# Landing wait in the first layer's gather, a ring of four in segment max, and a GpSimd release in adjacency

## The diff under test

In `middle`, GpSimd waits before group n for the landing of group n - 1, where it waited for that of group n - 4. In `segment_max` the ring holds four turns, all indices are copied at once before the gathers, the loop of GpSimd is unrolled, GpSimd itself waits for the slot that ScalarE has emptied, and TensorE and ScalarE loop over four turns in place of two. In `adjacency` the table is stored as two rows; TensorE loads 8 values per turn, and GpSimd loads the 8 eviction counts, waits for each and raises a semaphore that TensorE waits for.

```diff
-            nc.vector.tensor_scalar(m.table[:, :, 0], tmp_i[:, :], float(P), None, ALU.mult)
-            nc.vector.tensor_scalar(m.table[:, :, 1], slot_i[:, :], 1.0, None, ALU.add)
+            nc.vector.tensor_scalar(m.table[:, 0, :], tmp_i[:, :], float(P), None, ALU.mult)
+            nc.vector.tensor_scalar(m.table[:, 1, :], slot_i[:, :], 1.0, None, ALU.add)
...
+        @block.gpsimd
+        def _(pool):
+            def turn(q, h):
+                n = 2 * q + h
+                _, cleared_by = nc.values_load_multi_w_load_instructions(
+                    m.table[0:1, 1, bass.ds(n * BT, BT)], engines=[mybir.EngineType.Pool], min_val=0,
+                    max_val=(NB - 1) * (WIDTH_SLOTS + 1), skip_runtime_bounds_check_because=COUNTED)
+                for j in range(BT):
+                    pool.wait_ge(evac, cleared_by[j] & 511)
+                    pool.sem_inc(freed, 1)
+
+            batches(pool, total, 1, 1, turn)
...
-                    m.table[0:1, bass.ds(n * BT, BT), :].rearrange("o t k -> o (t k)"), engines=[mybir.EngineType.PE], min_val=0,
+                    m.table[0:1, 0, bass.ds(n * BT, BT)], engines=[mybir.EngineType.PE], min_val=0,
...
-                    pe.wait_ge(evac, at[2 * j + 1] & 511)
+                    pe.wait_ge(freed, n * BT + j + 1)
                     for k in range(3):
-                        last = nc.tensor.matmul(sums[:, bass.ds(at[2 * j], P)], hot[:, h, j // 2, :, j % 2], heavy[:, h, k, j // 2, :, j % 2], start=False,
+                        last = nc.tensor.matmul(sums[:, bass.ds(at[j], P)], hot[:, h, j // 2, :, j % 2], heavy[:, h, k, j // 2, :, j % 2], start=False,
                                                 stop=True, skip_group_check=True)
                     last.then_inc(done, 1)
...
-                if n >= 4:
-                    pool.wait_ge(gathered[n % 4], n // 4 * 16 * TB)
+                if n >= 1:
+                    pool.wait_ge(gathered[(n - 1) % 4], ((n - 1) // 4 + 1) * 16 * TB)
...
+def fours(eng, total, body):
+
+    for j in range(4):
+        body(0, j)
+    with eng.Fori(0, total - 2) as i:
+        for j in range(4):
+            body(i + 1, j)
+    for j in range(4):
+        body(total - 1, j)
...
-        idx, ring = sb("idx", [P, 2, HB], I32), sb("ring", [P, 2, HB, W40])
+        idx, ring = sb("idx", [P, NT], I32), sb("ring", [P, DEEP, HB, W40])
...
-            gather(nc, m, pool, m.node40, idx, ring, idx_s, gathered, HB, HT // 2)
+            pool.wait_ge(idx_s, 1)
+            for n in range(HT):
+                if n >= DEEP:
+                    pool.wait_ge(held, n - DEEP + 1)
+                for j in range(HB):
+                    t = n * HB + j
+                    pool.indirect_dma_start(ring[:, n % DEEP, j, :], None, m.node40,
+                                            bass.IndirectOffsetOnAxis(ap=idx[:, t:t + 1], axis=0)).then_inc(gathered[n % DEEP], 16)
...
-            def indices(n, h):
-                nc.vector.tensor_copy(idx[:, h, :], slot_field(m, n * HB, HB, SRC)).then_inc(idx_s, 1)
...
-                if inside(n + 2):
-
-                    dve.wait_ge(held, n + 1)
-                    indices(n + 2, h)
...
+            nc.vector.tensor_copy(idx[:, :], m.fields[:, :, SRC]).then_inc(idx_s, 1)
             nc.vector.memset(m.top[:, :, :], 0.0).then_inc(cleared, 1)
             dve.wait_ge(cleared, 1)
-            for h in range(2):
-                indices(h, h)
...
-            batches(act, HT, 1, 1, turn)
+            fours(act, HT // 4, turn)
...
-                pe.wait_ge(gathered[h][0], (q + 1) * 16 * HB)
+                pe.wait_ge(gathered[k], (q + 1) * 16 * HB)
...
-            batches(pe, HT, 1, 1, turn)
+            fours(pe, HT // 4, turn)
```

More of the change, by code:

```diff
@@ L587, in adjacency @@
         sums = ps("sums", [P, 8 * 512])
-        names = ("rec_in", "step", "now_s", "near_s", "hot_s", "done", "evac", "copied", "cleared")
-        rec_in, step, now_s, near_s, hot_s, done, evac, copied, cleared = map(sem, names)
+        names = ("rec_in", "step", "now_s", "near_s", "hot_s", "done", "evac", "copied", "cleared", "freed")
+        rec_in, step, now_s, near_s, hot_s, done, evac, copied, cleared, freed = map(sem, names)
         saved = [sem(f"saved{k}") for k in range(GROUPS)]
@@ L1293, in segment_max @@
 def segment_max(nc, m):
+    DEEP = 4
     with ExitStack() as ctx:
         sb, ps, sem = makers(nc, ctx, "mx")
-        idx, ring = sb("idx", [P, 2, HB], I32), sb("ring", [P, 2, HB, W40])
+        idx, ring = sb("idx", [P, NT], I32), sb("ring", [P, DEEP, HB, W40])
         src_t, src_w = sb("src_t", [3 * D, 2, 512], BF16), sb("src_w", [P, 2, 512])
@@ L1302, in segment_max @@
         back, best = [ps("back0", [P, 2, 256]), ps("back1", [P, 2, 256])], ps("best", [P, 2, 256])
-        gathered, loaded = [[sem("gathered0")], [sem("gathered1")]], [sem("loaded0"), sem("loaded1")]
+        gathered, loaded = [sem(f"gathered{k}") for k in range(DEEP)], [sem("loaded0"), sem("loaded1")]
         names = ("idx_s", "src_s", "src_t_s", "wide_s", "src_w_s", "net_s", "logit_s", "run_s", "back_s", "run_e_s", "hot_s",
@@ L1369, in _, with sources @@
         def _(act):
-            def sources(q, h):
-                n = 2 * q + h
+            def sources(n, k):
                 act.wait_ge(src_s, n + 1)
-                nc.scalar.copy(src_t[:, h], src_ps[:, :]).then_inc(src_t_s, 1)
-                nc.scalar.copy(m.held[:, bass.ds(n * HB, HB), :], ring[:, h, :, 0:D]).then_inc(held, 1)
+                nc.scalar.copy(src_t[:, k % 2], src_ps[:, :]).then_inc(src_t_s, 1)
+                nc.scalar.copy(m.held[:, bass.ds(n * HB, HB), :], ring[:, k, :, 0:D]).then_inc(held, 1)
             def widened(n):
@@ L1379, in widened, with turn @@
                 nc.scalar.copy(src_w[:, :, :], wide[:, :, :]).then_inc(src_w_s, 1)
-            def turn(q, h):
-                n = 2 * q + h
+            def turn(q, j):
+                n, h = 4 * q + j, j % 2
                 if inside(n + 1):
-                    sources(q + h, 1 - h)
+                    sources(n + 1, (j + 1) % 4)
                     widened(n + 1)
@@ L1391, in _, with sources @@
             widened(0)
-            batches(act, HT, 1, 1, turn)
+            fours(act, HT // 4, turn)
         @block.tensor
         def _(pe):
-            def sources(q, h):
-                n = 2 * q + h
-                pe.wait_ge(gathered[h][0], (q + 1) * 16 * HB)
+            def sources(q, k):
+                n = 4 * q + k
+                pe.wait_ge(gathered[k], (q + 1) * 16 * HB)
                 wait(pe, src_t_s, n)
@@ L1402, in sources, with logits @@
                 for j in range(HB):
-                    last = nc.tensor.transpose(src_ps[:, j * P:(j + 1) * P], ring_bf[:, h, j, 2 * D:2 * W40], m.ident_bf[:, :])
+                    last = nc.tensor.transpose(src_ps[:, j * P:(j + 1) * P], ring_bf[:, k, j, 2 * D:2 * W40], m.ident_bf[:, :])
                 last.then_inc(src_s, 1)
-            def logits(q, h):
-                n = 2 * q + h
+            def logits(q, k):
+                n, h = 4 * q + k, k % 2
                 pe.wait_ge(src_t_s, n + 1)
@@ L1413, in logits @@
                 last.then_inc(wide_s, 1)
-                pe.wait_ge(loaded[h], (q + 1) * 32)
+                pe.wait_ge(loaded[h], (2 * q + k // 2 + 1) * 32)
                 wait(pe, logit_s, n)
@@ L1418, in logits, with turn @@
                 last.then_inc(net_s, 1)
-            def turn(q, h):
-                n = 2 * q + h
+            def turn(q, i):
+                n, h = 4 * q + i, i % 2
                 if inside(n + 1):
-                    sources(q + h, 1 - h)
-                    logits(q + h, 1 - h)
+                    sources(q + (i + 1) // 4, (i + 1) % 4)
+                    logits(q + (i + 1) // 4, (i + 1) % 4)
                 pe.wait_ge(run_s, n + 1)
@@ L2242, in build @@
             rb = on(scope)
-            m.table, m.marks = rb("table", [1, NT2, 2], I32), rb("marks", [1, NB, 8], I32)
+            m.table, m.marks = rb("table", [1, 2, NT2], I32), rb("marks", [1, NB, 8], I32)
             bucket_table(nc, m)
```

## The program it belongs to

```python
# layer 0: messages by edge type, summed per destination
A = edge_emb[edge_type].reshape(-1, MSG_DIM, HID_DIM)
msg = jnp.einsum('emh,eh->em', A, features[edge_src])
m = jax.ops.segment_sum(msg, edge_dst, num_segments=n_nodes)
...
# layer 1: softmax over the edges of a destination
w_a = (efeat @ W_attn + b_attn).reshape(E, in_f, -1)
e2 = w_a * feat[src][:, :, None]
seg_max = jax.ops.segment_max(e2, dst, num_segments=N)
...
# layer 2: four graph convolutions with the same edge weights
h = x @ w
msg = norm[:, None] * h[src]
return jax.ops.segment_sum(msg, dst, num_segments=n) + b
```

## Where the time went without the edit

| | us |
|---|---|
| Median time of three runs | 8467.48 |
| Time of the profiled execution | 8466.47 |
| Its span | 8464.7 |
| Segment max, 2935 to 4135 us: TensorE, VectorE, ScalarE, GpSimd busy | 926.84, 1065.69, 570.93, 860.44 |
| VectorE's copies of indices in it (line 1331, 202 of them) | 37.2 |
| Adjacency, 5510 to 6140 us: TensorE, VectorE, ScalarE, GpSimd busy | 384.86, 579.64, 204.03, 0.00 |
| Granted TensorE clock in the windows 2300 to 2600, 2935 to 4135, 5510 to 6140 us | 0.50, 0.98, 0.81 of full speed |

### One profiled run, no edit

The page is one execution under the profiler, slowest core; times in us unless marked ns, Lnnn a source line. Parts: engine busy times, 40 slices in busy tenths (PEclk is TensorE's granted clock), DMA queues, the critical chain, the costliest instruction groups (busy, mean ns, idle before and its releaser), DMA issues. The chain is left out here.

```text
span 8464.7 us, 123102 instructions
## 1 busy us (share of the span) xinstructions
PE 5861.1 (69%) x33625; PEld 3957.0 (47%) x33626; DVE 6138.8 (73%) x12788; ACT 1635.5 (19%) x2872; POOL 4459.5 (53%) x4142
## 2 busy tenths in 40 slices
PE   3433333246444477777699999466559699999999
PEld 1333333236444355545455555255424366666555
DVE  5766666547333399998899999889900188888898
ACT  0011111001010144444222222034100022222000
POOL 0377777567777577777477777300000177777100
PEclk9999999955555599999899999678879755555899
DMA  2122222242111233333411111022065321112000
GB/s 97 32 52 53 52 53 52 42 111 69 36 38 36 37 80 80 80 79 78 54 44 43 44 43 44 13 94 100 31 257 206 144 33 31 32 31 32 3 0 1
DMA packets 487779, 514.79 MB, mean 61 GB/s; under 512 B 259365, under 2 KB 389805, under 8 KB 477106
## 3 DMA queue, kind: packets, MB, share of 16 engines
q1 hardware_dynamic: 344198, 446.65, 16.9%
q0 software_dynamic: 132160, 43.97, 6.6%
q10 hardware_dynamic: 11232, 21.73, 0.9%
HBM read 415.02 MB, written 95.99 MB: 60 GB/s over the span
## 5 line engine op out<-in xcount | busy, mean ns | idle before, releaser
L1257 POOL DMA_INDIRECT sh_ring<-node,sh_idx x832 | 859.3, 1033 | 1535.6 <-DVE sh_idx L1893 1277.1
L421 POOL DMA_INDIRECT slots<-rank_staged,rank_row_i x800 | 951.6, 1189 | 408.7 <-issue 213.4
L1505 POOL DMA_INDIRECT slots<-sm_rec,sm_row x832 | 906.0, 1089 | 356.9 <-issue 212.6
L1257 POOL DMA_INDIRECT mx_ring<-node,mx_idx x832 | 860.4, 1034 | 403.3 <-issue 239.3
L919 POOL DMA_INDIRECT mid_ring<-typed,mid_idx x832 | 876.5, 1054 | 258.7 <-issue 253.2
L401 PE MATMUL rank_found<-rank_next_sb,rank_hot_hi_t 25*125 25x128 f32 x1600 | 407.3, 430 | 833.8 <-ACT rank_next_sb L386 822.8
L1615 PE MATMUL sm_sums<-sm_both,sm_hot 128*128 128x512 f32 x1664 | 787.3, 596 | 0.4 <-DVE sm_both L1536 0.2
L401 PEld LDWEIGHTS rank_found<-rank_next_sb,rank_hot_hi_t 25*125 25x125 f32 x1600 | 353.5, 321 | 883.8 <-DVE rank_hot_hi_t L340 883.8
L1124 PE MATMUL mid_sums<-mid_ring,mid_hot_d 128*128 128x17 f32 x1664 | 391.7, 375 | 456.6 <-DMA mid_ring<-typed,mid_idx 444.2
L1124 PEld LDWEIGHTS mid_sums<-mid_ring,mid_hot_d 128*128 128x128 f32 x1664 | 383.4, 312 | 473.1 <-issue 473.1
L2133 PE MATMUL srl_sums<-srl_outer,srl_hot_lo 128*128 128x400 f32 x1664 | 561.4, 501 | 7.4 <-DVE srl_outer L2115 7.4
(11 more groups left out here) (403 smaller groups left out, 13627.8 us busy)
## 6 DMA issues: line engine op xcount, KB each, us to landing
strips<-near SPq DMA_DIRECT2D x76, 1600.0 KB, 10.7
mx_far<-far_row SPq DMA_DIRECT2D x208, 256.0 KB
rank_key_row<-key_rows SPq DMA_DIRECT2D x200, 244.1 KB
near<-adj_whole SPq DMA_DIRECT2D x175, 256.0 KB, 2.0
sm_low<-low_row SPq DMA_DIRECT2D x208, 128.0 KB
sh_low<-low_row SPq DMA_DIRECT2D x104, 256.0 KB, 3.3
feat_t<-mid_out ACTq DMA_DIRECT2D x104, 204.0 KB
mx_feat<-feat_t SPq DMA_DIRECT2D x208, 102.0 KB
```

The source lines that it names most:

```text
L421: pool.indirect_dma_start(m.slots, bass.IndirectOffsetOnAxis(ap=row_i[:, h, j:j + 1], axis=0), staged[:, h, j, :], None).then_inc(sent[h], 16)
L1257: pool.indirect_dma_start(ring[:, h, j, :], None, table, bass.IndirectOffsetOnAxis(ap=idx[:, h, j:j + 1], axis=0)).then_inc(part, 16)
L1505: pool.indirect_dma_start(m.slots2, bass.IndirectOffsetOnAxis(ap=row2[:, t:t + 1], axis=0), rec2[:, t, :], None).then_inc(ordered, 16)
```

## Forecast, written ahead of the run

Each stage has its own limit: GpSimd's issue pace in first layer and segment max, VectorE's 580 busy of 630 us in adjacency. Sum: 8467 + 150 - 65 - 10 = 8542 us, range 8495 to 8580 us.

## Measured

About level: a run takes 0.35% more time than it did.

The changed kernel takes 8493.55 us, the median of nine runs (8487.97 to 8501.83), against 8464.03 us for the kernel before, taken beside it (8457.83 to 8470.47). The ratio is 1.0035, 95% interval 1.0024 to 1.0045: slower by 0.35%, about 30 us.

A forecast was written before the change was run, and what follows sets the result against it.

The forecast's parts named there:

- First layer, forecast 150 us slower: First layer's gathers: each group may start only when the one before has landed, 103 times, 118 to 170 us, taken as 150.
- the bounds of 1.15 and 1.65 us: First layer: added delay per group, as its first gather comes 2.5 to 3.0 us after the last, instead of 1.36.
- Segment max, forecast 65 us faster: Segment max: ring of four and indices made once remove GpSimd's index waits, leaving its own pace; 65 us faster, at most 90.
- The 90 us of GpSimd's waits inside the stage: Segment max: of GpSimd's 164 us of waits for the index copy, 74 precede the stage and 90 lie inside it.
- GpSimd's own pace, 1100 to 1135 us: Segment max: time left once GpSimd's waits go, from 860 us of work and 239 us of issue gaps; window was 1200.
- Adjacency, forecast 10 us faster: Adjacency: TensorE's 100 us of issue gaps halve at best, its 67 us of eviction waits stay; 10 us faster.
- VectorE's 36 us of waits for TensorE: Adjacency: VectorE is busy 580 of 630 us and waits 36 us for TensorE, claimed as the most that can be won.
- its waits for evictions stay: Adjacency: TensorE's 67 us of waits for evictions were to remain and get a hop through GpSimd.
- the starting figure of 8467 us: Whole kernel: the time before the change, to which the prediction added its three stage terms.
- its strongest case for the other side, 8455 us: Whole kernel: landing wait costs only 115 us, segment max gives 90, adjacency 36 and a little loop overhead; ends near 8455.

## Looking back

### Why the prediction was wrong in size and right in direction

The main cause of the slowdown is the landing wait in the first layer. With it alone taken back out of the changed kernel, the kernel took 8340.5 us against 8449.7 us for the kernel before, so that the ratio went from 1.0035 to 0.9875, a cost of about 135 us; the other two parts together gain about 106 us (0.0125 x 8464). What is left is the 30 us.

- **First layer, forecast 150 us slower: right in mechanism, 12 us too large.** GpSimd's pace of issue set this stage, and TensorE was already waiting. After each of 103 groups of eight gathers GpSimd now waits until the last one has landed, a drain: starts that were 1.25 us apart come 2.54 us apart. The stretch of gathers grew by 137.6 us, 1.34 us per drain. Waiting one group further back cost nothing (ratio 0.9879), and 104 more drains cost 138.9 us more in this stage, so it is the drain that costs, not a wait or a limit. I had taken 1.46 us per drain, between the bounds of 1.15 and 1.65 us from the median landing time. The traces also show where 29 us went the other way: GpSimd's mean time per gather fell from 1054 to 1019 ns with the pauses.
 The Trainium skill, in "DMA: Bandwidth & Descriptors", section "Anatomy of one DMA — SWDGE (gpsimd) path", puts the fixed cost of a transfer issued by GpSimd at about 2 us, most of it the receipt that the last bytes have been written. This case's trace has 2.4 us from issue to landing in the median, and 2.2 us at least, so it agrees roughly and is a little higher.
- **Segment max, forecast 65 us faster: right in mechanism, and in size partly by luck.** Its steps gained 64.7 us: 8.9 us before the stage, where GpSimd's wait for the first indices fell from 74.3 to 65.4 us, and 55.8 us in it. The 90 us of GpSimd's waits inside the stage did go. What was to be left was GpSimd's own pace, 1100 to 1135 us. Its gathers now stretch over 1110 us without a wait to speak of (1.2 us for a free place in the ring), and until 4140 us they lead TensorE by 0.75 to 1.75 turns, though the ring has room for four: they pace it. The last eight turns then take some 25 us more than at that pace, with 16.9 us of waits of TensorE for the features that SyncE loads for each turn, and bring the stage to 1135 us. The forecast did not have this end; that it took the slow end of its own span made the sum come out.
- **Adjacency, forecast 10 us faster: this is the step that failed.** It gained 46 us, in the trace and in the run with this part alone (ratio 0.9954). Two sentences of it were wrong. The first called VectorE's 36 us of waits for TensorE the most that can be won. In the traces VectorE's copy at the head of a turn starts 0.08 us before the instruction ahead of it has ended when it need not wait, and 0.27 us after when it waits. So its busy time also fell, from 565.8 to 557.0 us in the stage, and its idle time, of which only 36.3 us were listed as waits for TensorE, fell from 43.6 to 5.9 us: 8.8 + 37.7 = 46.5 us. The second said that TensorE's issue gaps halve at best and that its waits for evictions stay. It priced what TensorE lost as waits, and I took little of it as reachable. In fact TensorE was late because it loaded 16 register values at the head of each turn: with its 16 values back, and all else in adjacency as in the change, the stage lasted 608.4 us, the 609.4 us of before, and the kernel had ratio 1.0002. With 8 values it no longer makes VectorE wait, and the stage lasted 562.9 us. The other half of this part, GpSimd's release in place of TensorE's own wait, was worth nothing as long as TensorE loaded 16 values. Whether it is needed beside the 8 is open: address and count packed into 8 values that TensorE takes apart itself lasted 771.6 us, as the taking apart cost more than the load saved. And GpSimd's own load matters as much: with every second of 16 values picked there, in place of 8 side by side, the stage lasted 625.7 us.
- **The lower clock in adjacency is not needed for TensorE to be late.** Before, the granted clock in the stage was 0.81 of full speed on average, with batches of 24 matmuls that took 2.74 us at 0.50 (1.2 GHz) and 1.83 us at 1.00 (2.4 GHz); after, it was 0.99. That looks like a cause, but in a stretch at full clock, 5731 to 5753 us, a turn still took 3.58 us where VectorE alone needs 3.22. And turns start as little as 3.12 us apart at either clock: with 2.74 us of matmuls and 0.38 us of idle time (5559.3 to 5562.4 us), and with 1.85 and 1.27 us (5728.3 to 5731.4 us). How the pauses of TensorE and its clock depend on each other was not tried.

The sum was 150 - 65 - 10 = 75 us; measured in the traces it is 137.6 - 64.7 - 46.3 = 27 us. Three quarters of the miss is adjacency. The range began 28 us above the starting figure of 8467 us, and the prediction does not say what its lower end was made of; its strongest case for the other side, 8455 us, held adjacency to 36 us as well.

### What to carry to other kernels

Where one engine's issue sets the pace, a wait for its own last transfer costs about the landing time less one issue interval at every place where it stands. Here that estimate is 2.4 - 1.25 = 1.15 us and the measured cost 1.34 us per group, and nothing that can be seen when the wait is for the group before that. A stretch marked "issue" before the first matmul of a turn can be register loads, which the profile does not count as busy: count the values that an engine loads per turn and how they lie, and try fewer, before calling the stage bound by the engine that is busiest. When a limit on what can be won is read from idle time, leave room for instructions that overlap once nothing makes them wait.

### What was not expected of the hardware

- On TensorE a load of 16 register values per turn, in place of 8, made the turns 3.48 us long where 3.22 us is what VectorE needs (608.4 and 562.9 us for 175 turns): a price of at least 0.26 us per turn. What it is in full is hidden behind VectorE.
- On GpSimd a load of 8 values of which every second is picked made the turns 3.58 us (625.7 us), where 8 values side by side kept out of the way. Whether the number of values or the room that they span is what counts was not tried; on TensorE both doubled.
- Two more register operations per tile on TensorE, with 8 values to load, brought the turn to 4.41 us and its granted clock to 0.52.
- GpSimd's indirect DMA takes 0.94 us in the median, but in the first layer its mean was 1006 ns with 207 drains, 1019 with 103, and 1046 to 1054 with none. What lengthens single ones was not shown.
